# Graph and mixing layers on one core: the order of turns on TensorE, maxima moved to ScalarE, and a second issuer of expert weights

### Which function is being tuned?

```
xn = layernorm(x)
x = x + gat_3_layers(xn, src, dst) + mix_4_layers(xn)      # level 1
x = x + experts(layernorm(x))                              # 8 experts, width 1024, top 2
xn = layernorm(x)
x = x + gat_8_heads(xn, src, dst) + mix_elu(xn)            # level 2
x = x + experts(x), layernorm                              # 16 experts, width 512, top 2

# level 1, one layer of mixing (4 of them)
h = layernorm(x)
q = softmax(h @ Wq over a head's columns); k = softmax(h @ Wk over the nodes); v = h @ Wv
x = x + (q @ (k.T @ v)) @ Wo + bo
x = x + gelu(layernorm(x) @ W1 + b1) @ W2 + b2
# level 1, between two graph layers
h = relu(batchnorm(gat_layer(h)))                          # mean and variance over the nodes
# level 2, mixing
Q = elu(x @ Wq) + 1; K = elu(x @ Wk) + 1                   # = exp(min(q, 0)) + max(q, 0)
msg = layernorm((Q @ (K.T @ v) / (Q @ sum(K))) @ Wm)
x + layernorm(relu(concat(x, msg) @ W1) @ W2)
# level 2, graph: softmax over incoming edges of leaky_relu(x@W_u[src] + x@W_v[dst])
```

### What does the change do?

Four things are changed.

- Level 1, layers 1 and 2: TensorE turns the graph output's second half after the keys, not between the halves of the queries. ScalarE keeps that half after the queries' and keys' copies, and runs the graph ReLU after its scaling of the output matrix. VectorE's batch norm is cut in two: statistics where they were, scale and shift (`gat_scale`) after its own scaling of the output matrix.
- Experts of level 1: ScalarE issues the load of the up weights as soon as it is through with an expert; SyncE still issues the down weights after its last store.
- Level 2, mixing: the scores' parts are turned between the two query projections. ScalarE writes the maxima, with ReLU from the accumulators; VectorE writes only the minima, the keys' in three pieces.
- Level 2: GpSimd waits for the scores' parts (`uv_ready`) before its copy and two additions.

```
 ScalarE, experts of level 1:
+                        if e + 2 <= E0:
+                            u = (DEPTH + e) % 2
+                            up = t["moe0_w1"][e + 2] if e + 2 < E0 else t["mix1_w1"]
+                            act.dma_start(ff_w1[:, u, 0:up.shape[1]], up).then_inc(S["ffw_loaded%d" % u], 16)
 SyncE:
-                            load_ff(DEPTH + e + 2, t["moe0_w1"][e + 2], t["moe0_w2"][e + 2])
+                            sp.dma_start(ff_w2[:, u, 0:down.shape[1]], down).then_inc(S["ffw_loaded%d" % u], 16)
 GpSimd, level 2:
             pool.wait_ge(S["norm_ready"], NT * LAYER2_NORM)
+            pool.wait_ge(S["uv_ready"], 1)
             pool.memset(xh[:, :, :, DH:DH + 1], 1.0)
 ScalarE, level 1 (i is the layer):
                 elif i < GAT:
-                    gat_turn(i - 1)
+                    gat_turn(i - 1, 0)
                 act.wait_ge(S["qT_filled"], 2 * i + 2)
                 act.activation(q_T[:, 1, :], bank(0), ACT.Copy).then_inc(S["qT_act"], 1)
...
                 if 1 <= i < GAT:
-                    gat_relu(i - 1)
+                    gat_turn(i - 1, 1)
                 act.wait_ge(S["att_filled"], 2 * i + 2)
                 act.activation(mix_m[:, 1, :], bank(4, D), ACT.Copy, scale=k_inv[:, 1:2]).then_inc(S["att_act"], 1)
+                if 1 <= i < GAT:
+                    gat_relu(i - 1)
 VectorE, level 1:
                 ins.then_inc(S["bnvar_ready"], 1)
+
+            def gat_scale(l):
+                dve.wait_ge(S["bnvar_ready"], l + 1)
                 dve.wait_ge(S["bnrstd_ready"], l + 1)
...
                 dve.tensor_scalar(mix_m[:, 0, :], bank(2, D), k_inv[:, 0:1], None, ALU.mult).then_inc(S["att_dve"], 1)
+                if 1 <= i < GAT:
+                    gat_scale(i - 1)
                 residual(2 * i + 1, "proj_filled", i, x_mix)
 TensorE, level 1:
                 turn(q_tok, 0, bank(4)).then_inc(S["qT_filled"], 1)
-                if 1 <= i < GAT:
-                    gat_turn(i - 1, 1)
                 pe.wait_ge(S["k_exped"], KD * i + 1)
...
                 if i == 0:
                     count_block(2)
+                elif i < GAT:
+                    gat_turn(i - 1, 1)
                 pe.wait_ge(S["qT_act"], i + 1)
 ScalarE, level 2:
+            act.wait_ge(S["qk_min"], 1)
+            act.activation(k_exp[:, 0, :], bank(0), ACT.Relu).then_inc(S["qk_max"], 1)
             act.wait_ge(S["su_turned"], 1)
             act.activation(su_rows, bank(4)[0:3 * HEADS, :], ACT.Copy).then_inc(S["su_rows"], 1)
-            act.wait_ge(S["qk_min"], 1)
+            act.wait_ge(S["qk_min"], 2)
+            act.activation(k_exp[:, 1, :], bank(2), ACT.Relu).then_inc(S["qk_max"], 1)
+            act.wait_ge(S["qk_min"], KD)
             act.activation(q_T[:], q_T[:], ACT.Exp).then_inc(S["qk_exp"], 1)
-            act.wait_ge(S["qk_min"], 2)
+            for p in range(BANKS):
+                i0, i1 = bank_tiles(p)[0], bank_tiles(p)[-1] + 1
+                act.wait_ge(S["qk_min"], KD + p + 1)
+                act.activation(q_tok[:, i0:i1, :], tiles(mps[:, 0:NT * D])[:, i0:i1, :], ACT.Relu).then_inc(S["qk_max"], 1)
             act.activation(k_tok[:], k_tok[:], ACT.Exp).then_inc(S["qk_exp"], 1)
 VectorE, level 2:
             for k in range(KD):
                 dve.wait_ge(S["qk_filled"], k + 1)
-                dve.tensor_scalar(q_T[:, k, :], bank(2 * k), 0.0, None, ALU.min)
-                ins = dve.tensor_scalar(k_exp[:, k, :], bank(2 * k), 0.0, None, ALU.max)
-            link(ins)
-            dve.sem_inc(S["qk_min"], 1)
+                dve.tensor_scalar(q_T[:, k, :], bank(2 * k), 0.0, None, ALU.min).then_inc(S["qk_min"], 1)
             head_max(0)
             dve.wait_ge(S["qv_filled"], 2 * DEPTH + 1)
-            dve.tensor_scalar(k_tok[:], tiles(mps[:, 0:NT * D]), 0.0, None, ALU.min)
-            link(dve.tensor_scalar(q_tok[:], tiles(mps[:, 0:NT * D]), 0.0, None, ALU.max))
-            dve.sem_inc(S["qk_min"], 1)
+            for p in range(BANKS):
+                i0, i1 = bank_tiles(p)[0], bank_tiles(p)[-1] + 1
+                dve.tensor_scalar(k_tok[:, i0:i1, :], tiles(mps[:, 0:NT * D])[:, i0:i1, :], 0.0, None, ALU.min).then_inc(S["qk_min"], 1)
+            dve.wait_ge(S["qk_max"], KD)
             dve.wait_ge(S["qk_exp"], 1)
             dve.tensor_tensor(q_T[:], q_T[:], k_exp[:], ALU.add).then_inc(S["qk_ready"], 1)
+            dve.wait_ge(S["qk_max"], KD + BANKS)
             dve.wait_ge(S["qk_exp"], 2)
             link(dve.tensor_tensor(k_tok[:], k_tok[:], q_tok[:], ALU.add))
 TensorE, level 2:
             for m in range(KD):
                 product(bank(2 * m), [(weight(w, 0)[:, k, m * P:(m + 1) * P], normed_T[:, k, :]) for k in range(KD)])\
                     .then_inc(S["qk_filled"], 1)
-            pe.wait_ge(S["uv_ready"], 1)
-            turn_parts(lambda i: su_parts[:, i].rearrange("p a h -> p (a h)"), 3 * HEADS, bank(4)).then_inc(S["su_turned"], 1)
+                if m == 0:
+                    pe.wait_ge(S["uv_ready"], 1)
+                    turn_parts(lambda i: su_parts[:, i].rearrange("p a h -> p (a h)"), 3 * HEADS, bank(4)).then_inc(S["su_turned"], 1)
             head_row(0)
-            pe.wait_ge(S["qk_min"], 1)
+            pe.wait_ge(S["qk_max"], KD)
             tokens_by(normed_T, weight(w, 1), 0).then_inc(S["qv_filled"], 1)
```

More of the change, by code:

```diff
@@ L318, in build @@
                  "moe_bias_filled out_ready dve_step act_step pool_step uv_filled uv_ready hrow_filled hmax_done hshift_ready "
-                 "hr1_filled hr2_filled xh_ready prob2_taken down_kept var_part rstd_part centred hagg_filled hagg_kept hT_filled hT_kept qk_min qk_exp "
+                 "hr1_filled hr2_filled xh_ready prob2_taken down_kept var_part rstd_part centred hagg_filled hagg_kept hT_filled hT_kept qk_min qk_max qk_exp "
                  "qk_ready qk_filled num_filled num_kept chosen_ready ranks_filled slots_ready scattered hot_half hot_made "
@@ L412, in moe @@
                         store_chunks(chunk_i[0:1, e:e + 1])
-                        if e + 2 < E0:
-                            load_ff(DEPTH + e + 2, t["moe0_w1"][e + 2], t["moe0_w2"][e + 2])
-                        elif e + 2 == E0:
-                            load_ff(DEPTH + E0, t["mix1_w1"], t["mix1_w2"])
+                        if e + 2 <= E0:
+                            u = (DEPTH + e) % 2
+                            down = t["moe0_w2"][e + 2] if e + 2 < E0 else t["mix1_w2"]
+                            sp.dma_start(ff_w2[:, u, 0:down.shape[1]], down).then_inc(S["ffw_loaded%d" % u], 16)
                         if e == 1:
@@ L680, in exponentials, with gat_turn @@
                     act.activation(prob2[:, c % 2, :], bank(4), ACT.Exp, bias=score2[:, i:i + 1]).then_inc(S["exp_ready"], 1)
[L682 to L685, removed]
+            def gat_turn(l, k):
+                act.wait_ge(S["gatT_filled"], KD * l + k + 1)
+                act.activation(gat_pre[:, k, :], gps[:, 0:NP], ACT.Identity, bias=col("gat_b", l, k)).then_inc(S["gatT_kept"], 1)
             def gat_relu(l):
```

### Where does the old version spend its time?

One profiled execution on the slowest core, in us unless ns is written; L12 is line 12 of the kernel. 1 busy time (PEld: TensorE's weight loads), 2 busy tenths in 40 slices (PEclk: granted clock), 3 DMA queues, 4 the chain that ended last, 5 costly groups with the idle time before them and its releaser, 6 DMA issues. The chain is left out here.

```text
span 872.5 us, 13315 instructions
## 1 busy us (share of the span) xinstructions
PE 735.5 (84%) x3885; PEld 534.5 (61%) x3886; DVE 480.6 (55%) x1302; ACT 271.3 (31%) x564; POOL 142.2 (16%) x180
## 2 busy tenths in 40 slices
PE   4777888899799979998999989959788747899991
PEld 3333336587658766875677989945654523468890
DVE  4788896065426452645045222236986997763336
ACT  1556562432343243422211222201105553012220
POOL 4100002020301020112316100035010100260005
PEclk9999999999999999999999999987889967899995
DMA  9910001000200021002022464433000200029613
GB/s 346 368 49 0 0 0 49 1 1 1 106 40 1 1 85 60 1 1 113 32 97 84 156 238 172 154 128 114 1 0 1 96 1 1 0 70 362 223 36 89
DMA packets 29426, 71.47 MB, mean 82 GB/s; under 512 B 2745, under 2 KB 20802, under 8 KB 25410
## 3 DMA queue, kind: packets, MB, share of 16 engines
q1 hardware_dynamic: 27458, 65.62, 20.7%
q0 software_dynamic: 1920, 5.25, 1.9%
HBM read 56.32 MB, written 14.53 MB: 81 GB/s over the span
## 5 line engine op out<-in xcount | busy, mean ns | idle before, releaser
L1555 PEld LDWEIGHTS mps<-q_T,ff_w 128*128 128x128 f32 x736 | 88.3, 195 | 7.9 <-issue 6.5
L1555 PE MATMUL mps<-q_T,ff_w 128*128 128x128 f32 x736 | 89.4, 279 | 4.3 <-DMA ff_w<-in_moe_w 2.6
L1873 PE MATMUL gps<-ff_w,att_T 128*128 128x256 f32 x368 | 85.5, 381 | 2.1 <-ACT att_T L782 1.7
L1555 PE MATMUL mps<-normed_T,ff_w 128*128 128x512 f32 (+1 forms) x288 | 82.3, 441 | 2.7 <-DVE normed_T L921 2.7
L463 POOL TENSOR_SCALAR var_eps<-mv 128x2 f32<-128x2 f32 (+1 forms) x36 | 10.0, 277 | 447.3 <-DVE mv L895 401.6
L1555 PE MATMUL mps<-ff_w,arena 128*128 128x256 f32 x360 | 79.0, 380 | 4.3 <-ACT arena L615 4.3
L1635 PE MATMUL gps<-graph 128*128 128x512 bf16 x352 | 65.7, 317 | 13.2 <-DVE graph L991 6.9
L1555 PEld LDWEIGHTS mps<-ff_w,arena 128*128 128x128 f32 x360 | 68.0, 190 | 14.4 <-ACT arena L615 5.4
L1873 PEld LDWEIGHTS gps<-ff_w,att_T 128*128 128x128 f32 x368 | 67.4, 190 | 11.6 <-ACT att_T L782 2.4
L1555 PEld LDWEIGHTS mps<-normed_T,ff_w 128*128 128x128 f32 x288 | 44.8, 193 | 39.9 <-issue 36.3
L1282 DVE TENSOR_SCALAR att_T<-mps,moe_b 128x128 f32<-128x128 f32 x92 | 29.7, 348 | 61.5 <-PE mps L1555 61.5
(11 more groups left out here) (359 smaller groups left out, 1218.2 us busy)
## 6 DMA issues: line engine op xcount, KB each, us to landing
ff_w<-in_moe_w SPq DMA_DIRECT2D x16, 1024.0 KB, 6.9
ff_w<-in_moe_w SPq DMA_DIRECT2D x24, 512.0 KB, 5.4
ff_w<-in_ff_w SPq DMA_DIRECT2D x8, 1024.0 KB, 11.2
mix_w<-in_mix_w SPq DMA_DIRECT2D x4, 1024.0 KB, 4.8
expert_out<-arena SPq DMA_DIRECT2D x32, 128.0 KB, 1.9
expert_in<-arena SPq DMA_DIRECT2D x1, 3456.0 KB, 25.4
expert_out<-arena SPq DMA_DIRECT2D x1, 3456.0 KB, 30.5
graph<-expert_in SPq DMA_DIRECT2D x1, 1792.0 KB, 11.5
```

Source lines behind the costliest of these rows:

```text
L1555: ins = pe.matmul(out[:, c:c + w], lhsT, rhs[:, c:c + w], start=(n == 0), stop=(n == len(pairs) - 1))
L1873: ins = pe.matmul(gps[:, 512:512 + D], hid_chunk[:, j, :], wd[:, j, :], start=(j == 0), stop=(j == J - 1))
```

### How long did it take before?

| | before |
|---|---|
| median of three runs | 872.54 us |
| profiled execution, its own time | 874.47 us |
| span of its trace | 872.5 us |
| granted TensorE clock, mean | 0.939 |
| TensorE matmul busy | 735.5 us (84%) |
| VectorE busy | 480.6 us (55%) |
| ScalarE busy | 271.3 us (31%) |
| GpSimd busy | 142.2 us (16%) |

### What did the forecast say?

TensorE was taken to set the pace in level 1, waiting at three kinds of place for reordered neighbours, with VectorE nearly always busy in level 2. Gains of 5.2 + 2.6 + 0.5 = 8.3 us gave 864.2 us, range 860.5 to 868.0.

### Did it help?

Faster: a run takes 1.1% less time than it did.

The kernel after takes 864.4 us, the median of six runs (863.11 to 866.49), beside 872.84 us for the kernel before on the same chip (six runs, 869.76 to 875.49). The ratio is 0.9894, 95% interval 0.9874 to 0.9914, which is 7.5 to 11.0 us less. The span of the profiled execution fell from 872.5 to 862.8 us.

A forecast was written before the change was run, and what follows sets the result against it.

The forecast's parts named there:

- the three terms: Gains forecast: 5.2 us in layers 1 and 2 of level 1, 2.6 us in the experts, 0.5 us in level 2.
- 1.8 us for the turns: Layers 1 and 2: graph's second half turned behind the keys ends a 1.68 us wait; context products start about 1.8 us sooner.
- 0.6 for the batch norm's scale: Layers 1 and 2: with the scale moved behind, about 0.6 us of TensorE's 1.19 us idle time for the context goes.
- 0.2 for the ReLU ahead of ScalarE's scaling: Layers 1 and 2: the 1.73 us ReLU holds ScalarE's scaling of the output matrix for some 0.2 us.
- Expert weights: forecast 2.6 us: Experts: one load starts about 4 us sooner on ScalarE, so TensorE's single 2.6 us wait for weights goes.
- Level 2: forecast 0.5 us: Level 2: one 1.48 us pass leaves VectorE, ScalarE's ReLUs take about 1 us back; products on the keys start 0.5 us sooner.
- the stall of 2.70 us on VectorE: Level 2: the split's subtraction on 40 columns, beside GpSimd's adding, drops to about 0.4 us; TensorE was not waiting for it.
- The way to a slower kernel: Level 2: GpSimd's 8 us hold VectorE's minima and first maxima, extra ScalarE step adds 1 us; about 874 us; slower 0.03.

### Why was the prediction right on the whole, and where its terms were off?

The forecast was 864.2 us against 872.5, a gain of 8.3 us made of 5.2 us in two layers of level 1, 2.6 us at a wait for expert weights and 0.5 us in level 2. The measured median is 864.4 us, and 7.5 to 11.0 us were gained. The direction and the order of the three terms hold, but two of them were mis-sized. That the median came within 0.2 us of the forecast is in part luck: the ratio of the runs, 0.9894, puts the gain at 9.3 us, and the spans of the two traces differ by 9.7. Against the forecast the traces have 0.26 us less from level 1, 0.95 more from the expert weights, and 0.75 more at places where nothing was changed.

**The main cause is the new order of the graph's work among the mixing's in layers 1 and 2 of level 1: 4.94 us of the 9.7 between the two spans.** With this part alone the kernel took 869.73 us beside 874.82 (ratio 0.9941), and both layers took 34.86 and 34.87 us, as with the whole change, against 37.34 and 37.33 before. Before, TensorE stood 1.68 us until ScalarE had kept the graph's first half, and the queries' second half and the keys stood behind that. The forecast said 1.8 us for the turns, 0.6 for the batch norm's scale and 0.2 for the ReLU ahead of ScalarE's scaling, 2.6 a layer. The rows show 1.84 (the start of the products of keys by values, 222.98 less 221.09, less the 0.05 that the kernel was ahead already), 0.61 (1.19 less 0.58 of idle time) and 0.03 (0.69 less 0.66), 2.48 a layer. The ReLU was the mis-sized term: in its old place it ended when ScalarE's input was all but ready (ScalarE's scaling started 1.22 us after the products of the output matrix, and 1.17 with the ReLU moved), so it held next to nothing. It still had to move with the scale: with the scale behind, the ReLU cannot start before 225.85 us, and ahead of ScalarE's scaling, which now starts at 225.31, it would hold that by some 2.3 us. This is an estimate from the rows after (225.85 and 1.73 less 225.31); no run moved one without the other.

The two halves of this part need each other. With the order of the turns alone (on TensorE and ScalarE, batch norm and ReLU as before) a layer gained 1.57 us (layer 2 of that kernel, 35.76 us), since VectorE then stood 0.9 us longer for the batch norm's scale than in the whole change, and made the context at 224.51 us instead of 223.59. With scale and ReLU moved alone it gained 0.63 us.

**Expert weights: forecast 2.6 us, gained 3.55.** The forecast took the wait at its own length and let all of it go. Neither is right. Before, the wait was 2.56 us and the next 32 products took 5.44 us instead of 3.81: the granted clock was 0.69 on average from 508.5 to 514 us, so part of them ran at 1.2 GHz and not at 2.4. Now 0.43 us of idle time is left, the granted clock stays at 1.00, and the products take 3.81 us. That is 2.13 of waiting and 1.63 of clock; 0.2 us was lost at the first of the experts, where two waits of TensorE for ScalarE's copies were 0.13 and 0.06 us longer. With the weight loads split alone the ratio was 0.9970 (0.9950 to 0.9991), 0.8 to 4.4 us, which the times alone cannot tell from 2.6. In six executions with both loads on SyncE the wait was 2.56 to 3.35 us, and the clock took 0 to 2.87 us more. The Trainium skill, page "TensorE: Matmul & The Clock Gate", section "HAM oscillation — how this bites in real kernels", describes a kernel in which each wait on DMA for the next operand leaves the products behind it at the lower clock. Here it is a single wait; the traces agree in five of those six executions, and in the sixth, with a wait of 2.73 us, the products took 3.81 us.

That ScalarE has a queue of its own does not seem to be what helps. The Trainium skill, page "DMA: Bandwidth & Descriptors", section "Issuing engines are not separate DMA queues", says that loads of all issuers run on the same 16 engines. This case's traces agree: around the wait they moved 372 to 395 GB/s in the kernel before, with one issuer, and 405 in the kernel after, with two. What helps, as the traces read, is the time of issue: the up weights left at 491.00 us, 4.28 us before the down weights. No run had SyncE itself issue them sooner, so this is argued and not tested.

**Level 2: forecast 0.5 us, gained 0.51.** With this part alone the ratio was 1.0007 (0.9985 to 1.0028), too small to see in times, and its trace has the message turned 0.52 us sooner; from the norm's turn to the message's, the six traces in which these engines do level 2 as before take 33.55 to 34.23 us, and the two with the change 33.10 and 33.09, so at least 0.45 us is gained there. The way there was half wrong: the products on the keys were to start 0.5 us sooner, and they start 0.14 us sooner. The key projection waits 1.28 us for ScalarE's second ReLU and starts 0.53 us later, the values' products behind it come as much later, and so does ScalarE's copy of the values: ScalarE stood idle 0.96 us ahead of that copy, waiting for TensorE, and TensorE's wait ahead of the products on the keys ended on it. The gain lies on VectorE, which reaches its second row of maxima 0.45 us sooner, is busy from there on, and sets the pace.

That the stall of 2.70 us on VectorE was off the path was right: with GpSimd's wait as the only change the subtraction took 0.20 us (forecast: 0.4), and the key projection started 12.03 us after the norm's turn against 12.02. The way to a slower kernel, GpSimd holding the minima and maxima by 8 us, did not come: beside its additions they took 0.81 and 0.82 us. (Its sum was also a little off: 864.2 and 8 and 1 make 873.2 us, not 874.) The Trainium skill, page "SBUF — State Buffer", section "SBUF: two separate sides", says that the port pair which VectorE and GpSimd share goes for a whole instruction to whichever starts first, and that a VectorE operation with two inputs in that memory needs it while GpSimd reads there. The traces agree on both sides: the subtraction has two such inputs, started at 602.14 us behind an addition of GpSimd's (601.89 to 604.78 us) and ended just behind it, at 604.84; the minima read an accumulator and were not held.

Another 0.42 us between the spans arose in the graph and experts of level 2 and 0.33 us between the experts of level 1 and the norm of level 2, where nothing was changed. No run here explains them. In the eight traces of this case the same two stretches take 216.0 to 218.5 us and 20.1 to 21.4, so both are within what executions differ by.

### What carries over to other kernels?

Where one engine's stream holds work of two chains, put the work that nobody waits for soon behind the work that ends the next wait, on every engine of the chain: here the order of the turns alone gave 1.57 us a layer, because VectorE still held the batch norm's last step, and all engines together gave 2.47. Price a wait of TensorE with the products behind it, by their duration at either clock, and as a range. Count what a moved operation frees at its own wait, not by its duration: a ReLU of 1.73 us had held its neighbour by 0.03 us, and a stall of 2.5 us nobody; but move with a step the work that waits for it, or it will hold what stands behind.

### What did the runs show of the hardware that was not expected?

- The clock after a wait is not the same from run to run. At one place, with waits of 2.56 to 3.35 us, the same 32 products took 3.81, 5.15, 5.44 or 6.68 us. In layer 1 of the kernel with the turns reordered alone, idle times of 1.45 and 0.69 us ahead of the output product were followed by 6.24 us for it (granted clock 0.64), in layer 2 the same idle times by 4.55 us (1.00). One trace can hide a gain of 1.57 us in this way.
- The down weights' issue took 1.19 us on SyncE in the kernel after and 0.68 us with the split alone, and only the former had 0.43 us of waiting left. Whether the one causes the other, and what made the issue longer, was not tried.
